# The drain of a gated mixture-of-experts kernel: scatter order, early padding and later expert weights

**Profiler page.** One profiled execution on the slowest core, in us unless ns is written; L12 is line 12 of the kernel. 1 busy time (PEld: TensorE's weight loads), 2 busy tenths in 40 slices (PEclk: granted clock), 3 DMA queues, 4 the chain that ended last, 5 costly groups with the idle time before them and its releaser, 6 DMA issues.

```text
span 1166.4 us, 31274 instructions
## 1 busy us (share of the span) xinstructions
PE 1030.6 (88%) x10600; PEld 860.5 (74%) x10617; DVE 700.2 (60%) x1780; ACT 447.9 (38%) x940; POOL 350.0 (30%) x377
## 2 busy tenths in 40 slices
PE   3898799999999999999999976089999999999985
PEld 2787677777777777777777754078888888888874
DVE  1301477777777778777787755445555555555543
ACT  1364444444444444444445423032233223332231
POOL 3200113234223423242323323312333333333322
PEclk9899899989999899899998977589999999999998
DMA  8497033314331333134322347636433333333321
GB/s 294 145 314 263 11 127 128 119 44 144 136 121 42 136 136 127 53 118 144 117 80 92 136 182 290 217 88 156 61 55 51 52 46 52 55 49 42 39 39 20
DMA packets 104522, 131.72 MB, mean 113 GB/s; under 512 B 56640, under 2 KB 93696, under 8 KB 96928
## 3 DMA queue, kind: packets, MB, share of 16 engines
q1 hardware_dynamic: 85552, 107.63, 28.6%
q0 software_dynamic: 13488, 18.27, 9.3%
q10 hardware_dynamic: 5440, 5.28, 1.4%
HBM read 63.39 MB, written 58.44 MB: 104 GB/s over the span
## 4 chain that ended last, share of the span: by engine, by line
PE 41%; issue 31%; POOL 13%; DMA 5%; DVE 3%; another core or an unknown queue 3%; ACT 1%; SPq 1%; POOLq 0%; ACTq 0%; DVEq 0%
PE bank L577 41%; POOL rows_by_expert L524 5%; DMA rows_by_expert<-rows,pos_u 4%; POOL shift L502 4%; POOL rows L515 1%; POOL rows L513 1%; POOL rstd L507 1%; DVE w_all L1274 1%; DMA rows_by_expert<-pad_row 1%; DVE w_all L1294 0%; DVE w_all L1268 0%; SPq L407 0%; SPq L303 0%; DVE hid_s L1569 0%
## 5 line engine op out<-in xcount | busy, mean ns | idle before, releaser
L577 PE MATMUL bank<-w_all 32*128 32x64 f32 (+5 forms) x6016 | 466.1, 289 | 63.4 <-DVE w_all L1289 22.3
L577 PEld LDWEIGHTS bank<-w_all 32*128 32x128 f32 (+4 forms) x6016 | 367.8, 166 | 143.9 <-issue 71.5
L577 PE MATMUL bank<-sxt,w_all 128*128 128x256 f16 (+1 forms) x1872 | 202.4, 265 | 31.3 <-DMA sxt<-rows_by_expert 30.8
L1169 ACT ACTIVATE stage<-bank,b_all 128x256 f32<-128x256 f32 (+1 forms) x312 | 124.9, 452 | 258.0 <-PE bank L577 257.3
L577 PEld LDWEIGHTS bank<-sxt,w_all 128*128 x1872 | 173.6, 98 | 55.8 <-issue 33.3
L577 PE MATMUL bank<-w_all,hid_s 128*128 x1704 | 192.5, 273 | 6.4 <-DVE hid_s L1569 5.0
L577 PEld LDWEIGHTS bank<-w_all,hid_s 128*128 128x128 f16 x1704 | 165.2, 98 | 28.8 <-issue 9.5
L563 POOL DMA_INDIRECT out<-ys,tails x71 | 115.4, 1626 | 31.9 <-issue 28.7
L1567 DVE CAST hid_s<-stage 128x512 f16<-128x512 f32 (+1 forms) x156 | 63.7, 409 | 81.6 <-ACT stage L1169 77.4
L502 POOL TENSOR_TENSOR shift<-row_max,diag_ones 128x512 bf16<-128x512 f32 x64 | 65.4, 1044 | 150.3 <-DVE row_max L1342 112.0
L1569 DVE TENSOR_TENSOR hid_s<-stage,hid_s 128x512 f16<-128x512 f32 (+1 forms) x156 | 100.7, 646 | 5.4
(11 more groups left out here) (175 smaller groups left out, 987.3 us busy)
## 6 DMA issues: line engine op xcount, KB each, us to landing
stage<-fw SPq DMA_DIRECT2D x16, 1024.0 KB, 6.8
z_weights<-w_all SPq DMA_DIRECT2D x8, 2048.0 KB, 8.5
w_all<-z_weights SPq DMA_DIRECT2D x16, 1024.0 KB, 6.5
w_split<-hid_s SPq DMA_DIRECT2D x16, 1024.0 KB, 4.9
w_all<-w_split SPq DMA_DIRECT2D x8, 2048.0 KB, 7.9
w_all<-x_t SPq DMA_DIRECT2D x16, 256.0 KB, 2.9
out<-acc ACTq DMA_DIRECT2D x16, 256.0 KB, 2.1
sxt<-rows_by_expert SPq DMA_TRANSPOSE x156
```

Source lines behind the costliest of these rows:

```text
L577: return nc.tensor.matmul(o, l, r, start=first, stop=last, skip_group_check=True)
L1169: last = A(hid[:, f, 0:n_rows], bank[n][:, (f % 2) * TB:(f % 2) * TB + n_rows], ACT.Gelu_apprx_tanh, scale=1.0 / W_SCALE, bias=b1_all[:, b ...
```

**Timings so far.**

- median of 3 runs: 1167.76 us (1166.12 to 1170.42)
- the profiled execution's own time: 1168.15 us
- its span in the profile: 1166.4 us
- TensorE (PE) matmul busy: 1030.6 us, 88% of the span
- VectorE (DVE), ScalarE (ACT), GpSimd (POOL) busy: 60%, 38%, 30%
- positions of the last group but one ready (VectorE, L1447): 714.5 + 0.2 us
- second norm's variance of the last group ready (VectorE, L1318): 723.9 + 0.2 us
- TensorE without matmuls ahead of the experts: 30.85 us, up to 763.43 us

**Computes.**

```python
x = x + attn(cond(x, cond_8))            # recurrence over 64 tokens, 16 heads
z = cond2(x, cond_8)                     # a weight matrix per sequence
h = layernorm(z, ln1)
z = z + softmax_attention(h) @ Wo        # 16 heads of 16
m = layernorm(z, ln2)                    # the second norm
probs = softmax(m @ Wg)                  # 8 experts
wts, idx = top_k(probs, 2); wts /= sum(wts)
h1 = gelu(m @ W1[e] + b1[e])             # 256 -> 1024
ye = h1 @ W2[e] + b2[e]                  # 1024 -> 256
x = x + z + sum over the two chosen experts of wts * ye
```

**Patch.** GpSimd scatters the last group but one ahead of the last second norm, not behind it. The places of the padding come from the counts without the last group, so they are known one pass earlier; 512 rows of padding are written there in place of 256 (the 256 rows that the last group can add at most, and the 256 of before), and the last group's scatter waits until all the padding has landed. ScalarE issues its four pads behind `keep_context` of the last group, and loads the gelu table by a small activation of its own. Expert weights 4 and 5 are no longer loaded during the last attention, but with 6 and 7, behind the row loads of the first four tiles.

```diff
--- before.py
+++ after.py
@@ -35,6 +35,7 @@
 TB = ST * P
 REGION = NTOK + TB
 NROWS = E * REGION + TB
+PAD_ROWS = TB + GT
 
 
 FULL = NTOK * K // TB
@@ -173,6 +174,7 @@
         x1_keep = carve([P, NT, D])
         ring = arena[:, E * WE - RING * QB * D:E * WE].rearrange("p (r b o) -> p r b o", r=RING, b=QB)
         tick_s = sb("tick_s", [P, 2])
+        tables_tick = sb("tables_tick", [P, 2])
         pool_tick = sb("pool_tick", [P, 2])
         stats = sb("stats", [P, 2, NT, 6])
         mv = sb("mv", [P, 2, NT, 2])
@@ -256,7 +258,7 @@
                  "qb_ready qb_kept kb_ready kb_kept kp_kept qp_kept vb_ready vb_kept smax_ready max_kept shift_made st_ready p_kept "
                  "pv_ready ctx_kept ctxt_ready ctxt_kept wo_ready z2_kept acc_made x_copied mt_ready mt_kept gate_ready lg_made "
                  "logits_kept ex_made stage_in high_made split_made split_out m_made rows_made ranks_ready ranks_kept pos_made scattered acc_out "
-                 "w_in pads_out tables_made zero_rows h_ready h_kept hid_split hi_made "
+                 "w_in gelu_loaded ticks_cleared pads_out tables_made zero_rows h_ready h_kept hid_split hi_made "
                  "ye_ready y_biased ye_kept added ").split()
         names += [f"rows_in{k}" for k in range(UNROLL)]
         names += [f"tails_in{k}" for k in range(UNROLL)]
@@ -298,10 +300,10 @@
         def fill_up(queue, experts):
 
             queue.wait_ge(s["tables_made"], START + 1)
-            pads = pad_row[:, :].bitcast(I32).unsqueeze(1).to_broadcast([P, ST, ROW // 2])
+            pads = pad_row[:, :].bitcast(I32).unsqueeze(1).to_broadcast([P, PAD_ROWS // P, ROW // 2])
             for e in experts:
-                at = queue.value_load(pad_at[0:1, e:e + 1], min_val=0, max_val=E * REGION)
-                queue.dma_start(xs[bass.ds(at, TB), :].rearrange("(n p) w -> p n w", p=P), pads).then_inc(s["pads_out"], 16)
+                at = queue.value_load(pad_at[0:1, e:e + 1], min_val=0, max_val=E * REGION - PAD_ROWS)
+                queue.dma_start(xs[bass.ds(at, PAD_ROWS), :].rearrange("(n p) w -> p n w", p=P), pads).then_inc(s["pads_out"], 16)
 
         @block.sync
         def _(sp):
@@ -387,13 +389,9 @@
             sp.wait_ge(s["vb_ready"], START + NG)
             expert_in(3)
 
-            sp.wait_ge(s["pv_ready"], START + NG * NT)
-            expert_in(4)
-            expert_in(5)
-            halves_out(NG - 1)
-
             sp.wait_ge(s["zero_rows"], START + 32)
             fill_up(sp, range(0, E, 2))
+            halves_out(NG - 1)
             sp.wait_ge(s["pads_out"], START + (E + 1) * 16)
             sp.wait_ge(s["scattered"], 16 + NG * K * NT * 16)
             sp.wait_ge(s["tables_made"], START + 3)
@@ -420,10 +418,11 @@
                 row_before = row
 
             sp.wait_ge(s["split_out"], START + NG * 16)
+            sp.wait_ge(s["pv_ready"], START + NG * NT)
             sp.wait_ge(s["acc_made"], START + NG)
             sp.wait_ge(s["gate_ready"], START + NG)
             sp.wait_ge(s["m_made"], START + NG)
-            for e in range(6, E):
+            for e in range(4, E):
                 expert_in(e)
             with sp.Fori(1, NI) as i:
                 row_before = row_of(i * UNROLL - 1)
@@ -514,10 +513,12 @@
                 pool.wait_ge(s["high_rows"], START + i + 1)
                 G.tensor_tensor(rows[:, :, D:2 * D], m_tm[:, :, :], rows[:, :, 0:D], ALU.subtract).then_inc(s["rows_made"], 1)
 
-            def scatter(i):
+            def scatter(i, last=False):
 
                 pool.wait_ge(s["rows_made"], START + i + 1)
                 pool.wait_ge(s["pos_made"], START + i + 1)
+                if last:
+                    pool.wait_ge(s["pads_out"], START + (E + 1) * 16)
                 tick(i)
                 for t in range(NT):
                     for k in range(K):
@@ -548,10 +549,10 @@
             groups(1, send=False)
             with pool.Fori(2, NG) as h:
                 groups(h)
+            scatter(NG - 2)
             second_norm(NG - 1)
-            scatter(NG - 2)
             expert_rows(NG - 1)
-            scatter(NG - 1)
+            scatter(NG - 1, last=True)
 
             pool.wait_ge(s["acc_out"], START + NG * 16)
 
@@ -1150,12 +1151,14 @@
                 groups(i)
             groups(NG, begin=False)
             keep_context(NG - 1)
+            wait("zero_rows", 32)
+            fill_up(act, range(1, E, 2))
             keep_second_norm(NG - 1)
             keep_logits(NG - 1)
             router(NG - 1)
             put_out(NG - 1)
-            wait("zero_rows", 32)
-            fill_up(act, range(1, E, 2))
+            wait("ticks_cleared", 1)
+            A(tables_tick[:, 0:1], tables_tick[:, 1:2], ACT.Gelu_apprx_tanh).then_inc(s["gelu_loaded"], 1)
             wait("tables_made", 3)
             wait("split_made", NG)
             wait("split_out", NG * 16)
@@ -1203,6 +1206,7 @@
                 V.tensor_copy(tick_s[:, 0:1], tick_s[:, 1:2])
 
             V.memset(tick_s[:, :], 0.0)
+            V.memset(tables_tick[:, :], 0.0).then_inc(s["ticks_cleared"], 1)
             wait("consts_made", CONSTS)
             wait("first_in", FIRST_IN)
             V.memset(region0[:, :], 0.0)
@@ -1488,6 +1492,8 @@
                 if finish:
                     keep_ranks(g)
                     rank_rows(g)
+                if not begin:
+                    pad_places()
                 keep_weighted(h, 0)
                 keep_weighted(h, 1)
 
@@ -1506,6 +1512,14 @@
             groups(2, send=False)
             with dve.Fori(3, NG) as i:
                 groups(i)
+            def link(ins):
+                then(ins, "table_steps")
+
+            def pad_places():
+                link(V.tensor_tensor(pad_at_f[:, :], count, region0[:, :], ALU.add))
+                V.tensor_copy(pad_at[:, :], pad_at_f[:, :]).then_inc(s["tables_made"], 1)
+
+            count = before[:, 0, :]
             groups(NG, begin=False)
             keep_z2(NG - 1)
             finish_z2(NG - 1)
@@ -1515,13 +1529,6 @@
             gates(NG - 1)
             keep_ranks(NG - 1)
             rank_rows(NG - 1)
-
-            def link(ins):
-                then(ins, "table_steps")
-
-            count = before[:, 0, :]
-            link(V.tensor_tensor(pad_at_f[:, :], count, region0[:, :], ALU.add))
-            V.tensor_copy(pad_at[:, :], pad_at_f[:, :]).then_inc(s["tables_made"], 1)
 
             V.tensor_scalar(count_2[:, 0:E], count, float(P), None, ALU.subtract)
             link(V.tensor_copy(count_2[:, E:SEGS], count))
```

**After the run.** The edit cost 0.52% of the run time.

The changed kernel takes 1175.05 us (median of 5 runs, 1174.18 to 1175.28) against 1167.76 us: ratio 1.0052, interval 1.0031 to 1.0073. The medians are 7.3 us apart, the means of the same runs 6.1 us (1174.9 against 1168.8), and it is the means that the ratio compares; the profiled span is 1173.3 us against 1166.4.

A forecast was written before the change was run, and what follows sets the result against it. The prediction took the drain's chain up to the first expert matmul, then TensorE, as the bounds. Tile 4 starting 1.5 us later and about 1.3 us of low clock summed to +2.8 us; it predicted 1170.3 us, range 1165.5 to 1174.5.

The forecast's parts named there:

- second slow start: At tile 4, after TensorE's idle time, the clock starts low again: about 1.3 us lost in all.
- The forecast's own terms: Tile 4 taken up 1.5 us later, and about 1.3 us for the clock starting low: +2.8 us.
- The way to the other side: Faster case: SyncE starts at 743, four loads take 7.1 us each, time 1165; with weights in time, 1157.

**Why the prediction missed the size of the loss.**

The prediction said that the drain would get 10 us shorter and that nearly all of it would be given back ahead of tile 4, by four serial weight loads and a second slow start, with 1170.3 us at the end and a range of 1165.5 to 1174.5. The course was right, the size was not. The median of 1175.05 us lies 0.55 us above the range, while 1167.76 us times the ratio of 1.0052 is 1173.8 us and lies in it; by either, 6 to 7 us were lost where 2.5 were forecast. "Within 0.5%" had a chance of 0.77 and "slower by over 0.5%" 0.16: the ratio falls just into the second, and its interval, 1.0031 to 1.0073, leaves both open. The forecast's own terms add up to +2.8 us, which would be 1170.6 us.

**The main cause.** Expert weights 4 to 7 are issued by SyncE between the rows of tile 3 and the rows of tile 4, each behind a wait for the one before. That took from 773.15 to 798.29 us, the rows of tile 4 were issued from 800.26, and TensorE, through with its first body at 793.97, stood 14.16 us until 808.13. The kernel before, with two weight loads there, took up tile 4 at 801.47 without a stop; behind tile 4 both take 365 us. With weights 4 and 5 alone moved in the kernel before, drain untouched, the time was 1180.86 us against 1167.99 and TensorE stood 14.34 us. With the late weights kept, but each tile's rows ahead of them and TensorE waiting for weights 0 to 3 alone, it was 1158.49 us. With that shorter wait of TensorE but the old order of SyncE it was 1176.02. So it is neither the bytes nor TensorE's wait for the weights that ends last, but the place of the row loads behind SyncE's waits. TensorE's wait for all eight weights ended only 1.7 us earlier, at 806.2, when weights 7 landed. The rows put first with that wait kept were not run; the gain to 1158.49 us took both.

The Trainium skill, page "DMA: Bandwidth & Descriptors", section "Anatomy of one DMA — SWDGE (gpsimd) path", says that "any semaphore wait happens on the issuing sequencer before dispatch". By that rule a transfer that needs nothing still stands behind the wait of the one issued ahead of it. The section follows a transfer that GpSimd issues; for those of SyncE here the trace agrees: weights 5 were issued at 783.15, when weights 4 had landed, and the rows of tile 4 were needed at 793.97 and issued at 800.26, 1.97 us behind the issue of weights 7.

**The drain.** The prediction let the last group's routing run on without a wait for the earlier scatter: positions at 735.4 were forecast and 735.9 measured (742.8 before). From its start at about 733 the 3.5 us that the same steps had taken before (739.3 to 742.8) would have given 736.5, so the half microsecond by which it hit is in part luck. It had the padding landed at 737 to 739 and SyncE's start at 746; the padding landed at 740.3, GpSimd stood 8.78 us for it, and SyncE started at 747.6. That term was 1.6 us short. The gain in the drain was real, 8.7 us up to the first expert matmul: with the weights late and the drain as before, the loss was 12.9 us instead of 7.3.

**The stretch of the weight loads: the terms that were too small.** From SyncE's start to the start of tile 4 the prediction had 57 us (746 to 803), and it was 60.5 (747.60 to 808.13). Its three parts:

| | forecast us | measured us |
|---|---|---|
| SyncE's start to the issue of weights 4 | 26.3 | 25.55 |
| issue of weights 4 to that of weights 7 | 22.8 | 25.14 |
| issue of weights 7 to the start of tile 4 | 8 | 9.84 |

The loads were priced at 7.6 us each, the spacing of the two that stand at this place in the kernel before. The first of the three steps measured 9.98 us, the others 7.66 and 7.45. That is 2.3 us. The cause of the long first step stays open: it stands right behind the last rows of tile 3 and beside the first result adds, but so does the first step of the kernel before with weights 4 and 5 moved, and that took 7.98 us. And the end was priced by the landing of weights 7, with the rows of tile 4 "at about the same time". Weights 7 landed 7.9 us behind their issue, at 806.2, but the rows came 1.7 us later still, at 807.9, and TensorE started 0.2 us behind them, which is 1.8 us. The trace of the kernel before already held this. Its weights 7 were issued at 790.2 us, and the issue of its rows of tile 4 lasted until 797.25, 7 us behind, with the last of them still to land:

```profile
792.22 5.03 SPq L407 DMA_TRANSPOSE sxt<-rows_by_expert  x4
```

With the 1.6 us of SyncE's later start, less 0.75 in the first line, that is the 5 us between 803 forecast and 808.1 measured.

**The second slow start.** It was priced at 1.3 us. The 48 matmuls of tile 4's first half took 6.74 us instead of 5.41, so 1.33, as forecast, at a granted clock of 0.64. But the kernel before had a gap of 0.79 us behind those matmuls that the changed one has not, and behind the start of tile 4 the difference is 0.3 us only. So the 6.9 us of span are 6.7 us up to tile 4, where 1.5 were forecast, and 0.3 behind it, where 1.3 were. The first start came out slower too: the first 96 matmuls took 13.07 us instead of 11.95, with a granted clock of 0.50 up to 758 and 0.79 in the four microseconds behind. This did not lengthen the kernel, as TensorE stood 14.16 us behind it all the same. What of this is the change and what the moment of the clock's rise was not tried; in the four experiments the same 96 matmuls took 12.15 to 12.94 us.

**The other parts.** The way to the other side did not come true: it had SyncE start at 743 and the loads 7.1 us apart, and measured were 747.6 and 7.45 to 9.98; that the weights would be in time was wrong by 14 us of idle time. The load of ScalarE's table for gelu, 1.28 us, now ends at 734.1, long before the experts. In the kernel before it came during the first up-projections (766.29 to 767.57), and TensorE did not stand still there, so no gain was due, and none shows.

**What weights 4 and 5 cost in the drain.** Putting them back where they were, in the changed kernel, gave 1171.55 us, still above the kernel before. TensorE had no second stop, but SyncE's pads stood behind the two loads, the last of them landed at 752.3, and the last scatter, which in the changed kernel waits for all pads, held the first expert matmul up to 766.8. Early padding pays only if it is early: the order "scatter behind the pads" makes a late pad a cost, and in the kernel before that order was not there.

**What to carry to other kernels.**

When a load is moved out of a busy stretch, ask what stands behind it in the stream that issues it: a chain of loads, each with a wait for the last, blocks every later transfer of that stream, also those that need none of them. Compare the end of that chain with the moment at which the consumer runs dry. Here both hang on the same start, that of SyncE: TensorE stood 14.16 us with the shorter drain and 14.34 us with the old one, and with the weights late in both the shorter drain still bought 5.8 us (1180.86 to 1175.05). The idle stretch itself went when less stood in the chain (with weights 4 and 5 back in the drain there was none ahead of tile 4) or when the rows went ahead of the loads. Interleave such loads with the transfers that are needed first, and let the consumer wait only for what it reads next: here the two together turned 1175.05 us into 1158.49, with weights 4 to 7 no earlier.

**What the runs showed of the hardware.**

Loads of 2 MB, each issued when the one before had landed, were 7.3 to 8.2 us apart behind the rows of tile 3 in most cases (7.66 and 7.45 in the changed kernel, 7.98, 8.22 and 7.32 in the kernel before with weights 4 and 5 moved). The first step behind the rows of tile 3 took 9.98 us in the changed kernel, 9.60 in the same with TensorE's shorter wait, and 7.98 in the other, and no run shows why. The padding of both streams, with weights 3, the earlier scatter and a store of weights, kept the transfer engines full, as the changed kernel's stretches show (columns: us, then for TensorE's matmuls and weight loads, VectorE, ScalarE and GpSimd busy us and instructions, PEclk, DMA share, GB/s; a share can come out above 1.00, as here):

```profile
716.00:726.00 10.00, 4.66 (x12) 3.25 (x12) 3.69 (x13) 0.59 (x1) 4.65 (x5) 0.67 1.01 334
726.00:733.00 7.00, 3.56 (x15) 3.06 (x15) 5.32 (x19) 1.14 (x4) 3.71 (x2) 0.50 1.12 308
733.00:741.00 8.00, 0.47 (x3) 0.36 (x2) 7.21 (x34) 1.32 (x2) 0.19 (x1) 0.50 0.85 287
```

A pad of 530 KB issued last into that queue took 14.8 us to land. The Trainium skill, page "DMA: Bandwidth & Descriptors", section "Issuing engines are not separate DMA queues", says that transfers started by different engines end up on the same 16 DMA engines and interleave, so that issuing from two saves only issue time. The trace agrees: with four pads each from SyncE and ScalarE the DMA share stood at 1.01 and 1.12, and ScalarE's last one, issued at 725.51, when SyncE's four had all been issued, landed at 740.3.
